# Four graph layers in one launch: the second gcn node stage scales rows by the degree's root only inside its norm, and the gin node stage stores from ScalarE

## The chip, the cores and the metric

The kernel runs on one core of a Trainium2 chip. The metric is the device time of one execution in microseconds. Before the change three timed executions took 5919.52, 5919.99 and 5924.05 us; the median is 5919.99.

## The reference, cut to what matters

`x` has 50,000 rows of 256 float32; `src` and `dst` are 50,000 edges, sorted by `dst`. Four layers follow each other, each added to its input and normalized over the row:

```python
edge_index = jnp.stack([src, dst])
x = _layernorm(x + _L0_gnn_ref(x, src, dst, W1, b1, W2, b2))           # gin
x = _layernorm(x + _L1_gnn_ref(x, edge_index, W1, W2))                 # gcn, two convolutions
x = _layernorm(x + _L2_gnn_ref(x, src, dst, edge_weight, W, b))        # two hops
x = _layernorm(x + _L3_gnn_ref(x, edge_index, weight, attn_l, attn_r)) # gat
# gin: (segment_sum(x[edge_col], edge_row) + x) @ W1 + b1, then @ W2 + b2
# gcn: two times segment_sum((h @ W)[src] * dinv[src] * dinv[dst], dst), self loops among the edges,
#      relu between them; dinv = 1 / sqrt(deg)
# _layernorm(x): (x - mean) / sqrt(var + 1e-5)
```

The gin stage of the kernel stores its normalized rows already multiplied by dinv (call them z1), which the gcn layer can then sum without weights. After the second gcn product p the layer needs, for each row, the norm of `z1 * root + p * dinv`, where `root` is the square root of the row's degree and `dinv` its reciprocal. The row `z1 * degree + p` is that row times `root`. Its norm is the same, if 1e-5 is multiplied by the degree as well: that is the identity the change uses.

## The kernel before, in words

Nodes lie on 128 partitions, 392 columns (T) on each; a tile is one column, 128 rows of 256 values, and a group (G) is 8 tiles, so that there are 49 groups. Each layer is an edge stage, which gathers rows by the edges' order and forms running sums into `runs`, and a node stage, which gathers for each node the end of its run and applies the weights. Stages follow each other behind a barrier of all engines; each has its own instruction streams, written out by hand.

`node_phase` (L1445) is the node stage of the kinds gin, gcn1, gcn2 and hop. Rings of 4 buffers (R) hold a group each of the gathered rows A, the loaded rows X, for gcn2 also Y (the rows z1), and the output O. PSUM rings of 4 hold transposed tiles (hT_ps) and products (out_ps). Per tile and in this order:

- GpSimd gathers a tile of A by an indirect DMA (L137; for gcn2 from group 4 on one that leaves out absent rows, L143). It may run 4 groups ahead, less half a group (L1516).
- VectorE adds A and X into h (`add`, L1686; for gcn2 L1689, where A is multiplied by 0 or 1 from the table `present`).
- TensorE transposes h (L1577), ScalarE copies the result (L1639), and TensorE multiplies it by the weights 2 tiles later (L1590; gin adds a bias by L1588).
- For gcn2, ScalarE multiplies the product by dinv, 3 tiles behind (`halve`, L1620), from columns 0 to 255 of the PSUM bank to columns 256 to 511.
- VectorE forms the output row 4 tiles behind (`residual`): gin adds X to the product (L1709), gcn2 adds Y times root to the halved product (L1705). One tile later `measure` takes the row's statistics (L1715).
- At tile 5 of the next group VectorE computes the variances of the group (`variance`, L1427 to L1433), ScalarE its root (L1614), and VectorE at tile 6 the scale and shift (L1438 to L1441).
- ScalarE norms the rows in place 15 tiles behind the additions (`norm`, L1609).

VectorE also copies, once a group, 8 columns of each table that the stage needs (`copy_factors`; for gcn2 present L1671, root L1673, dinv L1674) and, for gcn2, writes the columns 256 to 259 of O with the index of the next stage (L1700).

SyncE issues all loads and stores of a node stage from one stream. For each group g it waits for the sums of group g-4, loads X (gin in three DMAs, L1505 to L1507, since the node count does not fill the last partition; gcn2 in one, and then Y, L1536), waits for the norms of group g-3 and stores it (L1543). So load g+1 is issued behind the store of g-3:

Of the kernel before, what the change touches and what calls it, by code (L numbers as in the profile page):

```python
# [18 lines left out]
F32 = mybir.dt.float32  # L19
# [7 lines left out]
P = 128  # L27
# [1392 lines left out]
        step(*back(s.NG, s.NG % R, t, lag))  # L1420


def variance(e, chained, stats, small):

    mean2, diff, var = small[:, 0, :], small[:, 1, :], small[:, 2, :]  # L1427
    e.tensor_tensor(out=mean2, in0=stats[:, :, 1], in1=stats[:, :, 4], op=ALU.add)
    e.tensor_tensor(out=diff, in0=stats[:, :, 1], in1=stats[:, :, 4], op=ALU.subtract)
    chained(e.tensor_tensor(out=var, in0=stats[:, :, 2], in1=stats[:, :, 5], op=ALU.add))  # L1430
    chained(e.tensor_tensor(out=diff, in0=diff, in1=diff, op=ALU.mult))
    chained(e.scalar_tensor_tensor(out=var, in0=diff, scalar=D / 4.0, in1=var, op0=ALU.mult, op1=ALU.add))
    return e.tensor_scalar(var, var, 1.0 / D, EPS, ALU.mult, ALU.add)  # L1433


# [9 lines left out]
def node_phase(nc, c, name, kind, runs, end, x_in, out, weight, bias=None, y_in=None, ragged=0,  # L1445
# [14 lines left out]
    summed_in = kind in ("gin", "gcn1", "gcn2")  # L1460
    normed_out = kind in ("gin", "gcn2", "hop")
    RINGS = 4

    PRODUCT, KEEP, LEAD, NORM = 2, 3, 4, G + 7

    with ExitStack() as ctx:
# [5 lines left out]
        def ring(n, shape, dt, k=R):  # L1472
# [12 lines left out]
        out_ps = [ctx.enter_context(nc.psum_tensor(f"{name}_out_ps{b}", [P, 512], F32)) for b in range(RINGS)]  # L1485
        factored, added, turned, copied, multiplied, summed = (
            sem("factored"), sem("added"), sem("turned"), sem("copied"), sem("multiplied"), sem("summed"))
        halved, measured, chain, root_asked, root_done, factors, normed = (
            sem("halved"), sem("measured"), sem("chain"), sem("root_asked"), sem("root_done"),
            sem("factors"), sem("normed"))  # L1490
        got = got_semaphores(sem)
        loaded = [sem(f"loaded{b}") for b in range(R)]
        put = [sem(f"put{b}") for b in range(R)]
# [4 lines left out]
        def in_rows(view, g, full, dst, e, sm):  # L1498

            if not ragged:  # L1500
                e.dma_start(dst, tile_rows(view, g)).then_inc(sm, 16)
                return
            top = view[0:(P - 1) * T, :].rearrange("(p t) d -> p t d", t=T)
            rest = view[(P - 1) * T:s.N, :].rearrange("(p t) d -> p t d", p=1)
            e.dma_start(dst[0:112], tile_rows(top, g, 0, 112)).then_inc(sm, 16)  # L1505
            e.dma_start(dst[112:127], tile_rows(top, g, 112, 127)).then_inc(sm, 16)
            e.dma_start(dst[127:128], tile_rows(rest, g, 0, 1) if full else tile_rows(top, g, 126, 127)  # L1507
                        ).then_inc(sm, 16)

        with nc.Block(no_gpsimd_drain=True) as block:  # L1510
            @block.gpsimd
# [12 lines left out]
            @block.sync  # L1524
            def _(e):
                def load(g, b, full):
                    if not first(g):
                        if kind == "gcn1":
                            e.wait_ge(added, (g - R + 1) * G)
                        elif hop:  # L1530
                            e.wait_ge(turned, (g - R + 1) * G)
                        else:
                            e.wait_ge(summed, (g - R + 1) * G)
                    in_rows(x_in, g, full, X[b][:, :, :], e, loaded[b])
                    if Y:
                        e.dma_start(Y[b][:, :, :], tile_rows(y_in, g)).then_inc(loaded[b], 16)  # L1536

                def store(g, b):
                    if hop:
                        e.wait_ge(scored, g + 1)  # L1540
                        e.dma_start(tile_rows(scores, g), head[b][:, 2, :, :]).then_inc(put_scores[b], 16)
                    e.wait_ge(normed, (g + 1) * G)
                    e.dma_start(tile_rows(out, g), O[b][:, :, 0:D] if hop else O[b][:, :, :]  # L1543
                                ).then_inc(put[b], 16)

                def body(g, b, full=True):
                    load(g, b, full)
                    late = back(g, b, 0, 3 * G)
                    if late is not None:
                        store(late[0], late[1])  # L1550

                if sorter:
                    sorter.load(e)
                run_groups(e, s, body, ragged)
                if sorter:
                    e.wait_ge(sorter.loaded, 16)
                for k in (3, 2, 1):
                    store(NG - k, (NG - k) % R)
                for b in range(R):
                    e.wait_ge(put[b], 16 * uses(s, b))  # L1560
                    if hop:
                        e.wait_ge(put_scores[b], 16 * uses(s, b))
# [42 lines left out]
            def _(e):  # L1605
                def norm(g, b, t):
                    if t == 0:
                        e.wait_ge(factors, g + 1)
                    e.activation(O[b][:, t, 0:D], O[b][:, t, 0:D], ACT.Identity, scale=scale[b][:, t:t + 1],  # L1609
                                 bias=shift[b][:, t:t + 1]).then_inc(normed, 1)  # L1610

                def roots(g, b):
                    e.wait_ge(root_asked, g + 1)
                    e.activation(small[b][:, 3, :], small[b][:, 2, :], ACT.Sqrt).then_inc(root_done, 1)  # L1614

                def halve(g, b, t):
                    n = g * G + t
                    e.wait_ge(multiplied, n + 1)
                    e.wait_ge(factored, g + 1)
                    e.activation(out_ps[t % RINGS][:, D:2 * D], out_ps[t % RINGS][:, 0:D], ACT.Copy,  # L1620
                                 scale=factor[b][:, 0, t:t + 1]).then_inc(halved, 1)

                def rectify(g, b, t):
                    n = g * G + t
                    if t == 0 and not first(g):
                        e.wait_ge(put[b], (g - b) * (16 // R))
                    e.wait_ge(multiplied, n + 1)
                    e.wait_ge(factored, g + 1)
                    e.activation(O[b][:, t, :], out_ps[t % RINGS][:, 0:D], ACT.Relu,
                                 scale=factor[b][:, 0, t:t + 1]).then_inc(normed, 1)  # L1630

                def body(g, b):
                    for t in range(G):
# [6 lines left out]
                        late = back(g, b, t, KEEP)  # L1640
                        if late is not None and kind == "gcn1":
                            rectify(*late)
                        if late is not None and kind == "gcn2":
                            halve(*late)
                        if normed_out:
                            late = back(g, b, t, NORM)
                            if late is not None:
# [4 lines left out]
                if kind == "gin":  # L1652
                    e.activation(tables["root"][:, :], tables["degree"][:, :], ACT.Sqrt).then_inc(rooted, 1)
                run_groups(e, s, body)
                if kind in ("gcn1", "gcn2"):
                    behind(s, KEEP, rectify if kind == "gcn1" else halve)
                if normed_out:
                    for t in range(NORM):
                        if t == LEAD + 1:
# [4 lines left out]
            def _(e):  # L1664
                def copy_factors(g, b):

                    if kind == "gcn1" and not first(g):
                        e.wait_ge(normed, (g - R + 1) * G)
                    name = {"gin": "dinv", "gcn1": "dinv2", "gcn2": "dinv"}[kind]
                    if present is not None:  # L1670
                        e.tensor_copy(factor[b][:, 2, :], cols(present, g))  # L1671
                    if kind == "gcn2":
                        e.tensor_copy(factor[b][:, 1, :], cols(tables["root"], g))  # L1673
                    e.tensor_copy(factor[b][:, 0, :], cols(tables[name], g)).then_inc(factored, 1)  # L1674

                def add(g, b, t):
# [16 lines left out]
                def residual(g, b, t):  # L1693
# [2 lines left out]
                        e.wait_ge(put[b], (g - b) * (16 // R))  # L1696
                    if hop:
                        wait_rows(e, got, g, b, t)
                    if t == 0 and next_end is not None:
                        e.tensor_copy(O[b][:, :, D:OW], cols(next_end, g).unsqueeze(2).broadcast_to([P, G, H]))  # L1700
                    e.wait_ge(multiplied, n + 1)
                    ps = out_ps[t % RINGS][:, 0:PW]
                    if kind == "gcn2":
                        e.wait_ge(halved, n + 1)
                        e.scalar_tensor_tensor(out=O[b][:, t, 0:D], in0=Y[b][:, t, :],  # L1705
                                               scalar=factor[b][:, 1, t:t + 1], in1=out_ps[t % RINGS][:, D:2 * D],
                                               op0=ALU.mult, op1=ALU.add).then_inc(summed, 1)
                    else:
                        e.tensor_tensor(out=O[b][:, t, :], in0=ps, in1=(A if hop else X)[b][:, t, :],  # L1709
# [15 lines left out]

                def ask(g, b):
                    e.wait_ge(measured, (g + 1) * G)
                    variance(e, chained_from(g, [0]), stats[b], small[b]).then_inc(root_asked, 1)

                def finish(g, b):  # L1730
                    e.wait_ge(root_done, g + 1)
# [14 lines left out]
                def body(g, b):  # L1746
                    if summed_in:
                        copy_factors(g, b)
                    for t in range(G):
# [6 lines left out]
                        if normed_out:  # L1756
# [3 lines left out]
                            if back(g, b, 0, G) is not None:  # L1760
                                if t == LEAD + 1:
                                    ask(*back(g, b, 0, G)[:2])
                                if t == LEAD + 2:
                                    finish(*back(g, b, 0, G)[:2])

                if kind == "gin":
                    e.reciprocal(out=tables["dinv2"][:, :], in_=tables["degree"][:, :])
                    e.wait_ge(rooted, 1)
# [391 lines left out]
def gnn_stack(nc, a, out):  # L2160
# [6 lines left out]
    with ExitStack() as ctx:  # L2167
# [14 lines left out]
        def index_table(name):  # L2182
# [7 lines left out]
                  "fix_row": table("src_fix_row", I32, [P, 1]), "fix": table("src_fix", F32, [P, P])}  # L2190
        by_dst = {"unsorted": unsorted, "end": index_table("dst_end"), "other": index_table("dst_other"),
                  "same": table("dst_same", F32), "present": table("dst_present", F32), "degree": table("degree", F32),
                  "root": table("root", F32), "dinv": table("dinv", F32), "dinv2": table("dinv2", F32),
                  "fix_row": table("dst_fix_row", I32, [P, 1]), "fix": table("dst_fix", F32, [P, P])}
        edge_src, edge_dst = index_table("edge_src"), index_table("edge_dst")
        hop_index = index_table("hop_index")
# [58 lines left out]
```

## Time and profile before

| | |
|---|---|
| median of three timed runs | 5919.99 us |
| profiled execution | 5917.15 us, span 5915.5 us |
| busy: TensorE, VectorE, ScalarE, GpSimd | 3794.3, 4108.4, 3391.6, 4172.3 us |
| share of the span | 64%, 69%, 57%, 71% |
| bytes moved | 1432.80 MB, mean 242 GB/s |
| TensorE's mean granted clock | 0.823 of full speed |

The page's engine names are PE (TensorE's matmuls), PEld (its weight loads), DVE (VectorE), ACT (ScalarE), POOL (GpSimd) and SP (SyncE). Buffer numbers are left out of names, so gcn_n_O is O of either gcn node stage and has to be told apart by time or by line. "Idle before" is the idle time of the engine just ahead of an instruction, followed by what released it; with a wait for several semaphores this is inferred. The DMA share is the mean busy share of 16 DMA engines; packets that overlap on one engine can bring it above 1.

### The profile page before, as it was taken

What the parts mean: (1) busy time and instruction counts of PE and PEld (TensorE: products, weight loads), DVE (VectorE), ACT (ScalarE), POOL (GpSimd) and SP (SyncE); (2) the same over time, 40 slices, a digit from 0 to 9 for tenths busy, and PEclk for the clock granted to TensorE, in tenths of its full rate; (3) what the DMA queues carried; (4) which work ended last, traced back from release to release, by engine and by line L of the source; (5) the groups of instructions that cost most, each with busy time, mean ns of one, the idle gap of its engine ahead of it and who ended that gap; (6) DMA issues with size and microseconds to landing.
All of it is one profiled execution on the core that took longest, in us unless ns stands there. A gap on an engine that the chain in (4) does not pass through costs nothing. (4 is left out here: it accounts for less than half of the span.)

```text
span 5915.5 us, 90836 instructions
## 1 busy us (share of the span) xinstructions
PE 3794.3 (64%) x17737; PEld 2756.8 (47%) x17737; DVE 4108.4 (69%) x12091; ACT 3391.6 (57%) x8743; POOL 4172.3 (71%) x4331
## 2 busy tenths in 40 slices
PE   5664599910018881002888799989989995666665
PEld 1110277710017771001555577767777774444443
DVE  9777699967753336786998766656656665676676
ACT  9783366632335553323888755556656664655655
POOL 0777677757777776777776477767767776777775
PEclk9655699965559995556999999999999997888887
DMA  0666699956668885666888698888879994454554
GB/s 6 204 203 209 194 303 300 302 189 206 205 222 310 308 310 193 209 202 234 318 314 315 253 317 318 318 296 316 317 262 323 318 320 149 153 166 154 158 161 133
DMA packets 387706, 1432.80 MB, mean 242 GB/s; under 512 B 100152, under 2 KB 157028, under 8 KB 281300
## 3 DMA queue, kind: packets, MB, share of 16 engines
q1 hardware_dynamic: 186116, 934.88, 43.7%
q0 software_dynamic: 201424, 496.26, 27.9%
q14 instruction: 131, 1.07, 0.1%
q8 instruction: 35, 0.57, 0.0%
HBM read 881.97 MB, written 569.72 MB: 245 GB/s over the span
## 5 line engine op out<-in xcount | busy, mean ns | idle before, releaser
L137 POOL DMA_INDIRECT gcn_e_rows<-z,dst_other x784 | 759.0, 968 | 290.9 <-issue 216.9
L1310 PE MATMUL hop_e_out_ps<-w_hop,hop_e_hT 128*128 128x260 f32 x3136 | 836.9, 390 | 0.0
L1590 PE MATMUL gcn_n_out_ps<-w_gcn,gcn_n_hT 128*128 128x256 f32 x3136 | 818.6, 384 | 0.0
L1127 ACT ACTIVATE gcn_e_run<-gcn_e_run_ps 128x256 f32<-128x256 f32 x784 | 301.0, 384 | 717.2 <-DVE gcn_e_run_ps L1100 686.3
L1194 PE MATMUL gcn_e_carry<-gcn_e_run,dst_fix 128*128 128x256 f32 x4 | 2.4, 714 | 1026.0 <-ACT gcn_e_run L1127 1026.0
L137 POOL DMA_INDIRECT gin_e_rows<-in_x,src_other x392 | 384.5, 981 | 271.4 <-POOLq L113 152.3
L1310 PEld LDWEIGHTS hop_e_out_ps<-w_hop,hop_e_hT 128*128 128x128 f32 x3136 | 541.2, 193 | 64.2 <-ACT hop_e_hT L1342 6.9
L1590 PEld LDWEIGHTS gcn_n_out_ps<-w_gcn,gcn_n_hT 128*128 128x128 f32 x3136 | 542.4, 193 | 42.8 <-issue 0.2
L1100 DVE SCALAR_TENSOR_TENSOR gcn_e_run_ps<-gcn_e_run_ps,gcn_e_flag,gcn_e_rows 128x256 f32<-128x256 f32 x784 | 386.2, 493 | 251.7 <-DMA gcn_e_rows<-z,dst_other 213.5
L2020 PE MATMUL gat_out_ps<-w_gat,gat_hT 128*128 128x260 f32 x1568 | 531.4, 472 | 3.7 <-ACT gat_XT L2048 3.6
L137 POOL DMA_INDIRECT gcn_n_A<-runs,dst_end x424 | 411.8, 971 | 136.6 <-issue 119.7
L1639 ACT ACTIVATE gcn_n_hT<-gcn_n_hT_ps 128x256 f32<-128x256 f32 x784 | 300.9, 384 | 344.7 <-PE gcn_n_hT_ps L1577 344.3
L137 POOL DMA_INDIRECT hop_e_rows<-x,src_other x392 | 370.8, 946 | 178.2 <-issue 104.5
L1194 PEld LDWEIGHTS gcn_e_carry<-gcn_e_run,dst_fix 128*128 128x128 f32 x4 | 1.0, 310 | 1026.8 <-ACT gcn_e_run L1127 1026.8
L137 POOL DMA_INDIRECT gin_n_A<-runs,src_end x392 | 383.5, 978 | 131.5 <-issue 113.4
L143 POOL DMA_INDIRECT gcn_n_A<-runs,dst_end x360 | 369.3, 1026 | 140.9 <-issue 103.7
L137 POOL DMA_INDIRECT gat_A<-x,edge_dst x392 | 370.7, 946 | 136.3 <-issue 117.9
L137 POOL DMA_INDIRECT hop_n_A<-hops,src_end x392 | 370.9, 946 | 123.2 <-issue 106.3
L137 POOL DMA_INDIRECT hop_e_rows<-runs,hop_index x392 | 370.7, 946 | 123.2 <-issue 109.7
L137 POOL DMA_INDIRECT gat_L<-scores,edge_src x392 | 370.0, 944 | 119.4 <-issue 119.4
L2031 PE MATMUL gat_hT_ps<-ident,gat_A 128*128 128x128 f32 x784 | 198.2, 344 | 379.9 <-DMA gat_L<-scores,edge_src 379.8
L1577 PE MATMUL gcn_n_hT_ps<-ident,gcn_n_h 128*128 128x128 f32 x1568 | 323.7, 289 | 183.8 <-DVE gcn_n_h L1689 106.5
(371 smaller groups left out, 11320.3 us busy)
## 6 DMA issues: line engine op xcount, KB each, us to landing
gcn_n_X<-z SPq DMA_DIRECT2D x98, 1024.0 KB
runs<-gcn_e_run SPq DMA_DIRECT2D x96, 1024.0 KB
x<-gcn_n_O SPq DMA_DIRECT2D x49, 1040.0 KB
hop<-hop_e_made SPq DMA_DIRECT2D x49, 1040.0 KB
hop_e_first_made<-hop SPq DMA_DIRECT2D x49, 1040.0 KB
hops<-hop_e_made SPq DMA_DIRECT2D x49, 1040.0 KB
hop_n_X<-x SPq DMA_DIRECT2D x49, 1040.0 KB
z<-gin_n_O SPq DMA_DIRECT2D x49, 1024.0 KB
```

The source lines that it names most:

```text
L137: return e.indirect_dma_start(out=out, out_offset=None, in_=table, in_offset=bass.IndirectOffsetOnAxis(ap=index, axis=0))
L143: return e.indirect_dma_start(out=out, out_offset=None, in_=table, in_offset=bass.IndirectOffsetOnAxis(ap=index, axis=0), bounds_check=row ...
L1100: e.scalar_tensor_tensor(out=out, in0=before, scalar=flag[b][:, t:t + 1], in1=rows[b][:, t, :], op0=ALU.mult, op1=ALU.add).then_inc(summed, 1)
L1127: e.activation(run[b][:, t, :], run_ps[t % RUNS][:, 0:D], ACT.Copy).then_inc(copied, 1)
L1194: e.matmul(carry_ps[:, 0:D], tabs["fix"][:, :], run[(NG - 1) % R][:, G - 1, :], start=True, stop=True).then_inc(carried, 1)
L1310: last = e.matmul(out_ps[o][:, 0:WIDE], hT[t % RINGS][:, k, :], weight[:, k, :], start=(k == 0), stop=(k == KC - 1))
L1577: last = e.transpose(hT_ps[o][:, k, :], src[:, k * P:(k + 1) * P], c.ident[:, :])
L1590: last = e.matmul(dst, hT[o][:, k, :], weight[:, k, :], start=(k == 0 and bias is None), stop=(k == KC - 1))
L1639: e.activation(hT[o][:, :, :], hT_ps[o][:, 0:KC, :], ACT.Copy).then_inc(copied, 1)
L2020: last = e.matmul(out_ps[t % 2][:, 0:WIDE], hT[t % 2][:, k, :], weight[:, k, :], start=(k == 0), stop=(k == KC - 1))
L2031: last = e.transpose(hT_ps[t % 2][:, k, :], A[b][:, t, k * P:(k + 1) * P], c.ident[:, :])
```

## The change

In gcn2, `halve`, the copy of root and the wait for them are gone. The factor that `residual` multiplies Y by is now the degree, and the product is added unscaled from columns 0 to 255. The variance's last operation adds a row's EPS times degree from a new table `eps`, made once at the start of the stage by VectorE. The columns 256 to 259 of O are now written by ScalarE, ahead of the first norm of a group. In gin, each store is issued by ScalarE behind the last norm of its group, while SyncE issues only loads. The other kinds keep SyncE for both.

```diff
-def variance(e, chained, stats, small):
+def variance(e, chained, stats, small, eps=None):
...
+    if eps is not None:
+        return e.scalar_tensor_tensor(out=var, in0=var, scalar=1.0 / D, in1=eps, op0=ALU.mult, op1=ALU.add)
     return e.tensor_scalar(var, var, 1.0 / D, EPS, ALU.mult, ALU.add)
...
+    scalar_stores = kind == "gin"
...
+        def store(e, g, b):
+            if hop:
+                e.wait_ge(scored, g + 1)
+                e.dma_start(tile_rows(scores, g), head[b][:, 2, :, :]).then_inc(put_scores[b], 16)
+            e.wait_ge(normed, (g + 1) * G)
+            e.dma_start(tile_rows(out, g), O[b][:, :, 0:D] if hop else O[b][:, :, :]).then_inc(put[b], 16)
...
                     late = back(g, b, 0, 3 * G)
-                    if late is not None:
-                        store(late[0], late[1])
+                    if late is not None and not scalar_stores:
+                        store(e, late[0], late[1])
...
-                for k in (3, 2, 1):
-                    store(NG - k, (NG - k) % R)
+                if not scalar_stores:
+                    for k in (3, 2, 1):
+                        store(e, NG - k, (NG - k) % R)
...
                     if t == 0:
                         e.wait_ge(factors, g + 1)
+                        if next_end is not None:
+                            e.activation(O[b][:, t, D:OW], cols(next_end, g).unsqueeze(2).broadcast_to([P, G, H]), ACT.Copy)
                     e.activation(O[b][:, t, 0:D], O[b][:, t, 0:D], ACT.Identity, scale=scale[b][:, t:t + 1],
                                  bias=shift[b][:, t:t + 1]).then_inc(normed, 1)
+                    if t == G - 1 and scalar_stores:
+                        store(e, g, b)
...
-                def halve(g, b, t):
-                    n = g * G + t
-                    e.wait_ge(multiplied, n + 1)
-                    e.wait_ge(factored, g + 1)
-                    e.activation(out_ps[t % RINGS][:, D:2 * D], out_ps[t % RINGS][:, 0:D], ACT.Copy,
-                                 scale=factor[b][:, 0, t:t + 1]).then_inc(halved, 1)
...
-                        if late is not None and kind == "gcn2":
-                            halve(*late)
...
-                    name = {"gin": "dinv", "gcn1": "dinv2", "gcn2": "dinv"}[kind]
+                    name = {"gin": "dinv", "gcn1": "dinv2", "gcn2": "degree"}[kind]
...
-                    if kind == "gcn2":
-                        e.tensor_copy(factor[b][:, 1, :], cols(tables["root"], g))
...
-                    if t == 0 and next_end is not None:
-                        e.tensor_copy(O[b][:, :, D:OW], cols(next_end, g).unsqueeze(2).broadcast_to([P, G, H]))
...
-                        e.wait_ge(halved, n + 1)
                         e.scalar_tensor_tensor(out=O[b][:, t, 0:D], in0=Y[b][:, t, :],
-                                               scalar=factor[b][:, 1, t:t + 1], in1=out_ps[t % RINGS][:, D:2 * D],
+                                               scalar=factor[b][:, 0, t:t + 1], in1=ps,
                                                op0=ALU.mult, op1=ALU.add).then_inc(summed, 1)
...
-                    variance(e, chained_from(g, [0]), stats[b], small[b]).then_inc(root_asked, 1)
+                    variance(e, chained_from(g, [0]), stats[b], small[b],
+                             cols(tables["eps"], g) if kind == "gcn2" else None).then_inc(root_asked, 1)
...
+                if kind == "gcn2":
+                    e.tensor_scalar(tables["eps"][:, :], tables["degree"][:, :], EPS, None, ALU.mult).then_inc(eps_made, 1)
+                    e.wait_ge(eps_made, 1)
```

## Rows read from the trace of the kernel before

**Rows 1.** The page: the span, and each engine's busy time and share.
```profile
span 5915.5 us, 90836 instructions
PE 3794.3 (64%) x17737; PEld 2756.8 (47%) x17737; DVE 4108.4 (69%) x12091; ACT 3391.6 (57%) x8743; POOL 4172.3 (71%) x4331
```

**Rows 2.** Busy time by stretch; the last three columns are granted clock, DMA share, GB/s.
```profile
850.00:1150.00 300.00, 283.90 (x1594) 229.61 (x1593) 272.64 (x967) 201.06 (x484) 228.98 (x234) 1.00 1.02 302
1850.00:2200.00 350.00, 309.44 (x1647) 258.49 (x1648) 111.66 (x311) 205.25 (x548) 266.53 (x275) 0.98 0.86 307
2850.00:3050.00 200.00, 164.35 (x793) 113.13 (x794) 180.07 (x596) 162.75 (x413) 152.89 (x148) 1.00 0.87 313
3050.00:3300.00 250.00, 209.43 (x1012) 144.34 (x1012) 224.69 (x759) 207.25 (x527) 170.99 (x169) 1.00 0.86 315
```

**Rows 3.** Groups by line, gin, 850 to 1150: busy us, mean ns, idle before.
```profile
L137 POOL DMA_INDIRECT gin_n_A<-runs,src_end x234 | 229.3, 980 | 71.3 <-issue 66.8 <-DVE gin_n_h L1686 4.6
L1709 DVE TENSOR_TENSOR gin_n_O<-gin_n_out_ps,gin_n_X 128x256 f32<-128x256 f32 x228 | 95.4, 418 | 3.0
L1686 DVE TENSOR_TENSOR gin_n_h<-gin_n_A,gin_n_X 128x256 f32<-128x256 f32 x229 | 95.0, 415 | 19.6 <-DMA gin_n_X<-in_x 19.4
```

**Rows 4.** Groups by line, second gcn: 2850 to 3050 (two rows), then 3050 to 3300.
```profile
L1705 DVE SCALAR_TENSOR_TENSOR gcn_n_O<-gcn_n_Y,gcn_n_factor,gcn_n_out_ps 128x256 f32<-128x256 f32 x133 | 63.5, 477 | 15.1 <-PE gcn_n_out_ps L1590 15.1
L1673 DVE COPY gcn_n_factor<-root 128x8 f32 x17 | 5.1, 301 | 0.0
...
L1705 DVE SCALAR_TENSOR_TENSOR gcn_n_O<-gcn_n_Y,gcn_n_factor,gcn_n_out_ps 128x256 f32<-128x256 f32 x169 | 80.6, 477 | 19.4 <-PE gcn_n_out_ps L1590 19.3
L1620 ACT ACTIVATE gcn_n_out_ps<-gcn_n_out_ps,gcn_n_factor 128x256 f32<-128x256 f32 x168 | 75.1, 447 | 0.0
L1700 DVE CAST gcn_n_O<-src_end 128x32 f32 x21 | 6.6, 313 | 0.0
L1673 DVE COPY gcn_n_factor<-root 128x8 f32 x21 | 3.4, 164 | 0.0
```

**Rows 5.** Groups by line, GpSimd in the second gcn, 2850 to 3000.
```profile
L143 POOL DMA_INDIRECT gcn_n_A<-runs,dst_end x112 | 116.7, 1042 | 34.1 <-issue 28.3 <-DVE gcn_n_h L1689 5.8
```

**Rows 6.** Timeline, GpSimd's first gather after gin, first gcn, second gcn: idle in brackets.
```profile
1223.55 0.94 POOL L137 DMA_INDIRECT gcn_e_rows<-z,dst_other  x1 [38.84 <-POOLq L113]
...
2250.00 0.94 POOL L137 DMA_INDIRECT gcn_e_rows<-z,dst_other  x1 [13.87 <-POOLq L113]
...
3371.60 0.96 POOL L137 DMA_INDIRECT hop_e_rows<-x,src_other  x1 [59.07 <-POOLq L113]
```

**Rows 7.** Timeline of the second gcn: start us, duration us, engine, line, operation.
```profile
3047.69 0.38 ACT L1639 ACTIVATE gcn_n_hT<-gcn_n_hT_ps 128x256 f32<-128x256 f32 x1 [0.56 <-PE gcn_n_hT_ps L1577]
3047.97 0.45 ACT L1620 ACTIVATE gcn_n_out_ps<-gcn_n_out_ps,gcn_n_factor 128x256 f32<-128x256 f32 x1
...
3048.51 0.48 DVE L1705 SCALAR_TENSOR_TENSOR gcn_n_O<-gcn_n_Y,gcn_n_factor,gcn_n_out_ps 128x256 f32<-128x256 f32 x1 [0.39 <-PE gcn_n_out_ps L1590]
```

**Rows 8.** Timeline of gin, SyncE's queue (SPq) and one addition of VectorE.
```profile
987.26 0.38 SPq L1543 DMA_DIRECT2D z<-gin_n_O  x1
...
989.78 0.40 SPq L1507 DMA_DIRECT2D gin_n_X<-in_x  x1
...
999.32 0.43 DVE L1686 TENSOR_TENSOR gin_n_h<-gin_n_A,gin_n_X 128x256 f32<-128x256 f32 x1 [1.15 <-DMA gin_n_X<-in_x]
```

**Rows 9.** By tile: min/median/max ns, first and last start; then a wait, a group by line.
```profile
L1686 DVE TENSOR_TENSOR gin_n_h<-gin_n_A,gin_n_X x392: 398/409/499, 692.5 to 1206.7; 128x256 f32<-128x256 f32 x196
L1686 DVE TENSOR_TENSOR gcn_n_h<-gcn_n_A,gcn_n_X x392: 410/424/498, 1744.1 to 2238.4; 128x256 f32<-128x256 f32 x196
L1689 DVE SCALAR_TENSOR_TENSOR gcn_n_h<-gcn_n_A,gcn_n_factor,gcn_n_X x392: 459/469/544, 2770.1 to 3353.9; 128x256 f32<-128x256 f32 x196
  DMA gcn_n_Y<-z: 8.8, 1
...
L1767 DVE RECIPROCAL dinv<-degree 128x392 f32<-128x392 f32 x1 | 2.6, 2602 | 6.7 <-PEq L113 6.7
```

More of the change, by code:

```diff
@@ L1487, in node_phase @@
             sem("factored"), sem("added"), sem("turned"), sem("copied"), sem("multiplied"), sem("summed"))
-        halved, measured, chain, root_asked, root_done, factors, normed = (
-            sem("halved"), sem("measured"), sem("chain"), sem("root_asked"), sem("root_done"),
-            sem("factors"), sem("normed"))
+        measured, chain, root_asked, root_done, factors, normed = (
+            sem("measured"), sem("chain"), sem("root_asked"), sem("root_done"), sem("factors"), sem("normed"))
+        eps_made = sem("eps_made") if kind == "gcn2" else None
         got = got_semaphores(sem)
@@ L1536, in load @@
                         e.dma_start(Y[b][:, :, :], tile_rows(y_in, g)).then_inc(loaded[b], 16)
[L1538 to L1544, printed above, removed]
                 def body(g, b, full=True):
@@ L1608, in norm @@
                         e.wait_ge(factors, g + 1)
+                        if next_end is not None:
+                            e.activation(O[b][:, :, D:OW], cols(next_end, g).unsqueeze(2).broadcast_to([P, G, H]), ACT.Copy)
                     e.activation(O[b][:, t, 0:D], O[b][:, t, 0:D], ACT.Identity, scale=scale[b][:, t:t + 1],
                                  bias=shift[b][:, t:t + 1]).then_inc(normed, 1)
+                    if t == G - 1 and scalar_stores:
+                        store(e, g, b)
                 def roots(g, b):
@@ L1630, in rectify @@
                                  scale=factor[b][:, 0, t:t + 1]).then_inc(normed, 1)
+                    if t == G - 1 and scalar_stores:
+                        store(e, g, b)
                 def body(g, b):
@@ L1654, in _ @@
                 run_groups(e, s, body)
-                if kind in ("gcn1", "gcn2"):
-                    behind(s, KEEP, rectify if kind == "gcn1" else halve)
+                if kind == "gcn1":
+                    behind(s, KEEP, rectify)
                 if normed_out:
@@ L2192, in gnn_stack @@
                   "same": table("dst_same", F32), "present": table("dst_present", F32), "degree": table("degree", F32),
-                  "root": table("root", F32), "dinv": table("dinv", F32), "dinv2": table("dinv2", F32),
+                  "root": table("root", F32), "eps": table("eps", F32), "dinv": table("dinv", F32), "dinv2": table("dinv2", F32),
                   "fix_row": table("dst_fix_row", I32, [P, 1]), "fix": table("dst_fix", F32, [P, P])}
```

## The prediction

> **What bounds the kernel now.** I read the page first [rows 1]. No engine is busy for more than 71% of the span, so the shares settle nothing; the kernel is a row of stages with different limits. The profiled execution took 5917.15 us around a span of 5915.5; the median of the three timed runs is 5919.99, which is 2.84 above it. I sum against the first and add 2.84 at the end. The diff touches two stages, the gin node stage (about 682 to 1223 us) and the second gcn node stage (about 2762 to 3371 us).
>
> The view by stretch [rows 2] sets four stretches beside each other: gin, the first gcn node stage (untouched, a yardstick), and two of the second gcn. A group is 8 tiles. Gin: 229 additions and 234 gathers in 300 us [rows 3], so VectorE takes 10.48 us a group and GpSimd 10.26. Second gcn: 133 residuals in 200 us, then 169 in 250 [rows 4], so 12.03 and 11.83, mean 11.92; GpSimd issues 112 gathers in the first 150 us, where little holds it, 10.71 a group [rows 5]. In both stages VectorE falls behind the gathers. The ends of the stages show it [rows 6]: from its last gather to its next, GpSimd stands idle 59.07 us at the second gcn and 38.84 at gin, but 13.87 at the first gcn.
>
> What holds VectorE in the second gcn: it is busy 90% (224.69 of 250), and ahead of the residual (L1705) it is idle 15.1 us in the one stretch and 19.4 in the other, 0.115 us a tile, 0.92 a group [rows 4]. The view names PE as the releaser. The timeline speaks for another [rows 7]: ScalarE's halving (L1620) runs from 3047.97 to 3048.42, and the residual starts at 3048.51 after 0.39 idle. The halving itself comes behind ScalarE's copy of a later tile, which had waited 0.56 for a transpose. The halving writes the tile of PE's product, so the name alone can't tell the two apart.
>
> What holds it in gin: the addition waits for X, 19.4 us in 300, 0.68 a group [rows 3]. SyncE issues store g-4 at 987.26 and only then X of group g, the last of three loads at 989.78; the addition that opens a group at 999.32 had waited 1.15 us [rows 8]. The store waits for ScalarE's norms, 15 tiles behind the additions, so X is asked for 10 tiles before it is needed.
>
> **Second gcn, part by part.** Removed on ScalarE: 392 halvings of 0.447 us, 3.6 us a group on an engine busy 83%. They bring time only through the wait, 0.92 a group off VectorE's path. Nothing new stands there: the residual needs the product, and gin, with the same lags and a busier PE (95%), has next to no wait at its residual, 3.0 us over 228 [rows 3].
> Removed on VectorE: the copy of root and the cast of next_end, 0.164 and 0.313 us long [rows 4]. Small operations overlap their neighbours, so the two are worth between 0 and 0.48 a group; I take 0.16. In the first stretch, where GpSimd issues most densely, the same copy takes 0.301 [rows 4]: one copy less is another 0.14 there. So 12.03 - 0.91 - 0.16 - 0.14 = 10.82, and 11.83 - 0.92 - 0.16 = 10.75.
> GpSimd's own 10.71 stands right behind, and the transfers behind that: a share of 0.87 over 12.03 us is 10.5 us of engine time a group, 0.86 over 11.83 is 10.2. Three limits so close together cost a little more than the largest: I take 10.8. Of the 49 groups the first is startup: 47.5 x (11.92 - 10.8) = 53 us. The lower bound is VectorE without any idle time: 224.69 us for 169 tiles is 10.64 a group, less 0.16, so 10.48 and 68 us; the other end is rival C.
>
> Added: on ScalarE the broadcast of next_end once a group. Its nearest row is the same cast on VectorE, 0.313 [rows 4], against 3.6 freed; it is bare only in the drain, 0.3 us or nothing. On VectorE the product of degree and EPS, 128x392, once: a reciprocal of that width takes 2.6 us, the dearest it can be, and it lies under the 8.8 us that the first addition waits for Y [rows 9]. The variance's last operation changes its form on the same 8 columns, the residual reads its PSUM bank at another column: neither has a reason to cost or gain.
>
> **Gin, part by part.** Moved: 49 stores from SyncE to ScalarE. SyncE's load of X then waits only until the sums of group g-4 are done, 20 tiles before the need instead of 10, 26 us instead of 13. The wait for X goes: 10.48 - 0.68 = 9.80 a group, less than GpSimd's 10.26. Late next is the gather. VectorE ends the stage 22.0 us behind the last gather's end (1206.7 against 1223.55 - 38.84 = 1184.7) [rows 6, 9]; as it loses 0.22 a group, it began some 11 behind. Now it wins 0.46 a group, 22 us over 48 groups, so it catches up. How close: in the first gcn, at GpSimd's pace with the same traffic, the last addition starts 2.3 us behind (2238.4 against 2236.1). I take 5 us, as the queues share the engines here: 17 us won. That GpSimd waited 4.6 us for additions [rows 3] is mostly its usual gap between gathers: nothing.
>
> Paid on ScalarE: a store's issue of 0.38 us [rows 8] and the end of its own last norm, about 0.5 us a group. ScalarE is busy 201 of 300 us, so 3.4 us of each 10.3 are free. Behind the store stand the next copy of hT and with it PE's product, which is emitted after two more transposes, so with over a tile of slack. It is bare only in the drain, between the last norms: 1 us. Gin gives 16 net; bounds 0 and 19.
>
> At this place the Trainium skill, "DMA: Bandwidth & Descriptors", section "Issuing engines are not separate DMA queues", speaks against the change: issuing from several engines saves only the sequencer's time, since all of it runs on the same 16 DMA engines. By that rule alone the gin edit gives nothing.
>
> Sum: 5917.15 - 53 - 16 = 5848; plus 2.84: **5851 us**.
>
> **The rivals.**
> B, gin gains nothing: X is late because the DMA engines are full, not because it is asked for late, and full they stay. For it: a share of 1.02 in gin against 0.86 in the first gcn at the same rate [rows 2]. Against it: the first gcn moves 307 GB/s with room left. 5851 + 16 = 5867. The page's rule comes to the same time.
> C, transfers take the bound in the second gcn: 314 GB/s at 11.92 us becomes 347 at 10.8, more than any stretch of [rows 2]. Gin's traffic takes 20% more engine time per byte than the first gcn's (1.02/302 against 0.86/307). All of that here makes 10.35 into 12.4, and the edit gains nothing; half makes 11.3. Then 47.5 x 0.5 = 24 us are lost: 5875. Against it: SyncE issues the store, X and Y in one go, and Y delays one addition in the whole stage [rows 9].
> D, the releaser is as named: VectorE waits for PE, and does so without the halving too. Then only the small operations count, 0.16 x 48 = 8: 5920 - 8 - 16 = 5896. Against it stands the 0.09 us between the halving's end and the residual [rows 7].
> E, slower: in gin the store's issue holds ScalarE, because it queues behind SyncE's loads. Up to 3.4 us a group that costs nothing; beyond it the gin period grows. The gain of the second gcn is used up at 10.48 + 53/48 = 11.6 us a group, a block of 4.7 us; at 11.9 the time is 5920 - 53 + 68 = 5935. Against it: SyncE's own issues, one behind another, took 0.38 and 0.40 [rows 8].
>
> **How the numbers follow.** A measurement of this kernel can tell about 0.2%, 12 us, from no change. Chances: forecast 0.57 (its own range 5834 to 5862), B 0.16, C 0.16, D 0.06, E 0.05. The range of 8 in 10 takes in B and C up to 5882 and goes down to 5834, where most of the lower bounds are used. Faster: all but E and a sliver, 0.93; same 0.02; slower 0.05.
>
> **What would show it.** Right: in the second gcn next to no idle time before the residual, about 10.8 us a group, and GpSimd idle some 20 us at the stage's end instead of 59; in gin no wait for X, a wait for the gathers late in the stage, and GpSimd idle about 22 us at its end instead of 39. Wrong: additions of the second gcn waiting for X or Y, or a share near 1.0 with a period over 11 (C); the residual still waiting, now for PE in truth (D); gin's period unchanged and its wait now at A (B); ScalarE idle behind its DMA issues (E).

## The result and the profile after

The changed kernel takes 5853.81 us (median of four runs, 5853.1 to 5855.13) against 5920.02: a ratio of 0.9885, 95% interval 0.9871 to 0.99. That is 66 us faster; the forecast was 5851 in a range of 5834 to 5882. The profiled execution took 5854.49 us around a span of 5852.8.

(A slip in the diff shown ahead of the prediction: ScalarE's broadcast writes `O[b][:, :, D:OW]`, all tiles of the group at once, not `O[b][:, t, D:OW]`. It runs once a group, as described.)

Below, a stage's length runs from its first gather to the next stage's first gather, both read from GpSimd's timeline. That takes in the drain and leaves out every other stage. Each length comes from one profiled execution of a kernel. Gin went from 541.5 to 529.9 us, the second gcn from 610.0 to 555.3, and 54.7 + 11.7 = 66.4. The two profiled executions themselves differ by 5915.5 - 5852.8 = 62.7 us: the stages that the change does not touch took 3.7 us longer in the second, so the match of 66.4 with the 66 of the medians is in part chance.

From the page of the changed kernel: the span, the busy times, and the DMA queue (q10) that is new.

```profile
span 5852.8 us, 89655 instructions
PE 3756.8 (64%) x17737; PEld 2746.5 (47%) x17737; DVE 4081.3 (70%) x11994; ACT 3263.4 (56%) x8400; POOL 4180.9 (71%) x4331
q10 hardware_dynamic: 7056, 51.38, 2.2%
```

ScalarE lost 128 us of work, TensorE 38 and VectorE 27, and GpSimd gained 9. VectorE's 27 us are less than half of what was won in time, and TensorE has no operation less (17737 in both). The time fell mainly because idle time went, as the busy time by stretch shows: gin, then two stretches of the second gcn, in the columns of [rows 2].

```profile
850.00:1150.00 300.00, 289.77 (x1633) 233.78 (x1632) 275.39 (x992) 206.01 (x497) 228.74 (x234) 1.00 1.02 306
...
2820.00:3020.00 200.00, 172.46 (x881) 126.02 (x879) 189.02 (x628) 134.00 (x331) 154.29 (x150) 1.00 0.94 346
3020.00:3200.00 180.00, 156.67 (x799) 115.58 (x799) 171.08 (x563) 121.20 (x300) 139.53 (x133) 1.00 0.94 345
```

In the second gcn VectorE is now busy 95% of the time instead of 90%, and the traffic rose from 313 to 346 GB/s. The groups by line name what went and what came (gin 850 to 1150, then the second gcn 2820 to 3020):

```profile
L137 POOL DMA_INDIRECT gin_n_A<-runs,src_end x234 | 228.9, 978 | 71.3 <-issue 63.4 <-DVE gin_n_h L1685 7.9
L1685 DVE TENSOR_TENSOR gin_n_h<-gin_n_A,gin_n_X 128x256 f32<-128x256 f32 x234 | 97.8, 418 | 19.1 <-DMA gin_n_A<-runs,src_end 18.2 <-PE gin_n_hT_ps L1581 0.2
L1706 DVE TENSOR_TENSOR gin_n_O<-gin_n_out_ps,gin_n_X 128x256 f32<-128x256 f32 x234 | 97.7, 418 | 0.6
...
L143 POOL DMA_INDIRECT gcn_n_A<-runs,dst_end x150 | 155.4, 1036 | 45.7 <-issue 42.1 <-DVE gcn_n_h L1688 3.7
L1688 DVE SCALAR_TENSOR_TENSOR gcn_n_h<-gcn_n_A,gcn_n_factor,gcn_n_X 128x256 f32<-128x256 f32 x147 | 69.9, 476 | 6.5 <-DMA gcn_n_Y<-z 4.5 <-DVE gcn_n_factor L1673 0.9
L1702 DVE SCALAR_TENSOR_TENSOR gcn_n_O<-gcn_n_Y,gcn_n_factor,gcn_n_out_ps 128x256 f32<-128x256 f32 x146 | 69.4, 475 | 0.0
```

Against [rows 3]: gin's addition no longer waits for X but for A, the gathered rows, and does 234 tiles in 300 us, as many as GpSimd gathers. VectorE has caught up with the gathers. Against [rows 4]: the residual's idle time, 15.1 us, is 0.0, and 147 tiles in 200 us are 10.88 us a group. In its place the addition waits 4.5 us for Y, which it did not before.

The ends of the stages, against [rows 6] and [rows 9]: GpSimd's first gather after gin and after the second gcn, and then from the view by tile the last gathers and additions of each.

```profile
1210.95 0.94 POOL L137 DMA_INDIRECT gcn_e_rows<-z,dst_other  x1 [26.25 <-POOLq L113]
...
3307.24 0.96 POOL L137 DMA_INDIRECT hop_e_rows<-x,src_other  x1 [30.42 <-POOLq L113]
...
L137 POOL DMA_INDIRECT gin_n_A<-runs,src_end x392: 942/946/1244, 681.1 to 1183.8; - x196
L1685 DVE TENSOR_TENSOR gin_n_h<-gin_n_A,gin_n_X x392: 400/414/492, 692.6 to 1193.5; 128x256 f32<-128x256 f32 x196
...
L143 POOL DMA_INDIRECT gcn_n_A<-runs,dst_end x360: 994/999/1307, 2792.5 to 3275.8; - x180
L1688 DVE SCALAR_TENSOR_TENSOR gcn_n_h<-gcn_n_A,gcn_n_factor,gcn_n_X x392: 459/472/543, 2760.4 to 3290.1; 128x256 f32<-128x256 f32 x196
```

GpSimd's last gather of gin starts at 1183.8 in both kernels; only what comes behind it is shorter. The last addition starts 9.7 us after it instead of 22.9. In the second gcn GpSimd itself finishes sooner after its first gather, since VectorE seldom holds it back (5.2 us of waits for additions in the stage, against 37.8), and the last addition follows it by 14.3 us instead of 42.4.

### The profile page after: what moved, and what is told of

It reads as the page before. It is cut to its first block and busy times, and to the rows that moved or that the text cites. A ratio compares the mean times of both kernels' runs of the same rounds, so it can differ in the third digit from the quotient of the medians.

```text
span 5852.8 us, 89655 instructions
## 1 busy us (share of the span) xinstructions
PE 3756.8 (64%) x17737; PEld 2746.5 (47%) x17737; DVE 4081.3 (70%) x11994; ACT 3263.4 (56%) x8400; POOL 4180.9 (71%) x4331
## 5 line engine op out<-in xcount | busy, mean ns | idle before, releaser
L1594 PE MATMUL hop_n_out_ps<-w_hop_x,hop_n_hT 128*128 128x260 f32 x1568 | 418.0, 389 | 21.0 <-DVE hop_n_O L1706 16.6
```

The source lines that it names most:

```text
L1594: last = e.matmul(dst, hT[o][:, k, :], weight[:, k, :], start=(k == 0 and bias is None), stop=(k == KC - 1))
```

## The experiments

The experiments were measured in three series, in which the kernel before had medians of 5920.06, 5921.27 and 5922.08 us. Medians are compared within a series where they lie a few microseconds apart, and stage lengths beside them. A stage length, from one execution each, has its own spread. The second gcn, where its code was that of the changed kernel and its loads full, took 555.2 to 556.2 us in five traces. Gin took 528.3 to 535.8 us in seven with its stores from ScalarE and its loads as in the changed kernel, and 541.5 to 544.1 in three with the old order of requests and the old loads. So a few microseconds between two single traces of gin show nothing.

**The parts alone.**

```diff
-    scalar_stores = kind == "gin"
+    scalar_stores = False
```

> The changed kernel with gin's stores back on SyncE: the gcn2 part alone. If the two parts add up (theory), the time is 5853.8 + 12 = 5866 us, the second gcn stage takes 555 us from its first gather to the next stage's as in the changed kernel, and gin shows its wait for X again and 39 us of idle GpSimd at its end. Rival, the parts help each other (what gin's stage leaves in the queues or in the clock changes the later stage): the second gcn stage differs by more than 3 us from 555.

Measured: 5870.84 us (5864.11 to 5873.03), ratio 0.9914 (0.9899 to 0.9929). The second gcn took 556.2 us, gin 544.1 with 30.2 us of waiting for X and GpSimd idle 42.5 us at the end. The second gcn part stands by itself: 53.8 us won alone, 54.7 beside the other part. The median lies 5 us above the expected 5866, which gin's longer stage explains in part.

The other part is the kernel before, with only `if t == G - 1 and scalar_stores: store(e, g, b)` behind the norm and no store on SyncE in gin:

> The kernel before with gin's stores issued by ScalarE, nothing else. Theory: 12 us faster, 5908 us, all of it in gin (530 us instead of 541.5), with GpSimd idle 26 us at the stage's end. Rival B (the DMA engines are full and issuing from another engine gives nothing): 5920, gin at 541 us.

Measured: 5910.88 us, eleven runs (5904.38 to 5925.76), ratio 0.9984 (0.9975 to 0.9993). Gin took 535.8 us, at the long end of its kind, and the second gcn 610.1, unchanged. The gain in gin is there, but smaller than the expected 12: 9 us by the medians and 6 in the profiled execution. By the medians the two parts give 49 + 9 = 58 us of the 66, so that they add up is shown for the second gcn and not for gin. From that profile, the same two ends:

```profile
1219.94 0.94 POOL L137 DMA_INDIRECT gcn_e_rows<-z,dst_other  x1 [31.16 <-POOLq L113]
...
3370.32 0.96 POOL L137 DMA_INDIRECT hop_e_rows<-x,src_other  x1 [59.09 <-POOLq L113]
```

**Was it the halving that VectorE waited for, or the product, as the view named it?** The halvings keep ScalarE busy, but nobody waits for them:

```diff
-                        e.wait_ge(halved, n + 1)
                         e.scalar_tensor_tensor(out=O[b][:, t, 0:D], in0=Y[b][:, t, :],
-                            scalar=factor[b][:, 1, t:t + 1], in1=out_ps[t % RINGS][:, D:2 * D],
+                            scalar=factor[b][:, 1, t:t + 1], in1=ps,
...
-                    e.activation(out_ps[t % RINGS][:, D:2 * D], out_ps[t % RINGS][:, 0:D], ACT.Copy,
+                    e.activation(spare[t % 4][:, :], c.zero_rows[:, :], ACT.Copy,
                                  scale=factor[b][:, 0, t:t + 1]).then_inc(halved, 1)
```

> The kernel before, where ScalarE's 392 halvings of the second gcn stage still run at their place with their wait for the product, but read constant zeros and write a spare tile in SBUF; the residual takes the unscaled product and waits for the product only. The output rows are therefore not scaled by dinv before the norm. It parts ScalarE's load from VectorE's wait. Theory (VectorE waited for the halving): most of the gain comes, the idle time before the residual falls to about 0 and the period from 11.92 to about 11 us, 5920 - 43 = 5877 us. Rival D (VectorE waits for the product itself): the idle time stays and the time is 5920. Second rival (ScalarE's load counts by itself, since the copies of hT come late behind it): the idle time before the residual stays at about half and the time lies at 5895 or above.

Measured: 5873.28 us (5868.89 to 5875.59), ratio 0.992 (0.9905 to 0.9935). The second gcn took 559.7 us instead of 610.0. The groups by line of this kernel, 2850 to 3050:

```profile
L1621 ACT ACTIVATE gcn_n_spare<-zero_rows,gcn_n_factor 128x256 f32<-128x256 f32 x146 | 73.4, 503 | 0.0
L1690 DVE SCALAR_TENSOR_TENSOR gcn_n_h<-gcn_n_A,gcn_n_factor,gcn_n_X 128x256 f32<-128x256 f32 x146 | 69.3, 475 | 8.1 <-DMA gcn_n_Y<-z 7.3 <-DVE gcn_n_factor L1675 0.2
L1705 DVE SCALAR_TENSOR_TENSOR gcn_n_O<-gcn_n_Y,gcn_n_factor,gcn_n_out_ps 128x256 f32<-128x256 f32 x146 | 69.2, 474 | 0.0
```

ScalarE's spare operation takes 0.503 us, longer than the halving's 0.447, and yet VectorE's wait is gone, 0.0. So VectorE had waited for the halving, and the time that ScalarE spends on such an operation cost nearly nothing. The run also takes away the halving's own reading and writing of PSUM; what these cost beside the wait was not tried by itself. The stage is shorter by 610.0 - 559.7 = 50.3 us, over 49 groups 1.03 each; the wait's own row had shown 0.92. The view named the wrong releaser; halving and product write the same PSUM tile, which is the likely reason.

**The two small operations.** The changed kernel with them back on VectorE:

```diff
+                    if kind == "gcn2":
+                        e.tensor_copy(factor[b][:, 1, :], cols(tables["root"], g))
                     e.tensor_copy(factor[b][:, 0, :], cols(tables[name], g)).then_inc(factored, 1)
...
+                    if t == 0 and next_end is not None:
+                        e.tensor_copy(O[b][:, :, D:OW], cols(next_end, g).unsqueeze(2).broadcast_to([P, G, H]))
...
-                            e.activation(O[b][:, :, D:OW], cols(next_end, g).unsqueeze(2).broadcast_to([P, G, H]), ACT.Copy)
```

> The changed kernel with the two small operations of the second gcn stage back on VectorE (the copy of root, whose result nobody reads, and the cast of next_end; ScalarE's broadcast is gone). Theory (VectorE's own work is the limit there, both cost it 0.16 us a group and disturb GpSimd a little): 8 to 15 us slower than the changed kernel, 5862 to 5869. Rival (GpSimd or the transfers limit the stage now, VectorE has room): within 3 us of 5853.8.

Measured: 5858.47 us (5854.31 to 5859.77); the second gcn took 560.2 us against 555.3. That is 4.9 us, 0.10 a group, outside the 1 us by which the traces of the changed stage differ, and between both expectations: work given back to VectorE lengthens the stage, but by a third to two thirds of what I had put. In the trace GpSimd's last gather starts no later after its first (520.5 us against 523.9), and the last addition lies 22.6 us behind it instead of 14.3. Together with the run before this accounts for the stage: 50.3 + 4.9 = 55.2 against 54.7.

**Gin: the second engine, or the order of requests?** The stores stay on SyncE, one group later. They then stand behind a later load, and X is asked for about 18 tiles ahead without ScalarE issuing anything:

```diff
-    scalar_stores = kind == "gin"
+    scalar_stores = False
+    STORE = 4 if kind == "gin" else 3
...
-                    late = back(g, b, 0, 3 * G)
+                    late = back(g, b, 0, STORE * G)
```

> The changed kernel, but gin's stores are SyncE's again, each issued one group later: behind load g comes the store of g-4 instead of g-3, so that X is asked for about 18 tiles ahead (before: 10, with ScalarE's stores: 20). It asks whether gin's gain comes from the order of requests or from the second issuing engine. Theory (the order): as the changed kernel, 5854, no wait for X in gin, gin's stage 530 to 536 us. Rival (the stores' own queue is what helps): the wait for X comes back, 5866 to 5871, gin at 541 to 544.

Measured: 5859.18 us (5853.55 to 5860.98); gin took 530.5 us, as with ScalarE's stores. Its addition, 850 to 1150, waits for A and not for X:

```profile
L1686 DVE TENSOR_TENSOR gin_n_h<-gin_n_A,gin_n_X 128x256 f32<-128x256 f32 x233 | 97.2, 417 | 19.2 <-DMA gin_n_A<-runs,src_end 18.6 <-PE gin_n_hT_ps L1582 0.4
```

The order is what gains. Neither a second engine nor a second queue is needed. Its median lies 3 to 5 us above the changed kernel's in other series (5856.25 and 5853.81); in its trace both stages together are 1.3 us longer than in the changed kernel's, so most of that lies elsewhere.

**Was it the uneven split of X?** Gin's X comes in three DMAs of 112, 15 and 1 partitions. Two even ones (112 and 16), in the kernel before and in the changed one:

```diff
-            e.dma_start(dst[112:127], tile_rows(top, g, 112, 127)).then_inc(sm, 16)
-            e.dma_start(dst[127:128], tile_rows(rest, g, 0, 1) if full else tile_rows(top, g, 126, 127)
-                        ).then_inc(sm, 16)
+            e.dma_start(dst[112:128], tile_rows(top, g, 111, 127)).then_inc(sm, 16)
```

> The kernel before with the same two even loads of X in gin (last 16 partitions get their neighbours' rows). Theory (X came late because it was asked for only 10 tiles ahead): the wait for X, 28 us in the whole stage, stays above half, and the time falls by less than 6: 5914 to 5920. Rival (X came late because of the slow third DMA and its one engine): the wait goes, and with it all that moving the stores won, 5908 or less.

Measured: 5918.17 us (5912.6 to 5923.6), ratio 0.9994 (0.9985 to 1.0004). The wait for X fell only from 28.2 to 25.3 us in the stage, and gin took 537.3 us instead of 541.5. Nine tenths of the wait stay, so the third DMA does not explain it. Whether it costs anything is open: the medians can't be told apart, and the 4 us in gin come from one trace.

> The changed kernel with gin's X loaded by two DMAs (112 and 16 partitions) instead of three (112, 15 and 1); the last 16 partitions get their neighbours' rows, so the output of those partitions is wrong. It asks what keeps VectorE 9 us behind the last gather in gin, where 5 were forecast. Theory (the uneven split loads some DMA engines more, and gin's high share of 1.02 comes from there): the share falls towards 0.9, the lag of the last addition falls from 8.8 us towards 3, 3 to 6 us faster: 5848 to 5851. Rival (the share is from the traffic's mix, not from the split): share, lag and time stay, 5854.

Measured: 5859.48 us (5855.88 to 5860.08). The share in gin went from 1.02 to 0.99, the lag of the last addition from 9.7 to 7.6 us, the stage from 529.9 to 528.1. The changed kernel itself, run again, had a lag of 7.2 and a stage of 528.4, so none of this is a gain. The split is not where the high share comes from, and the expected 5848 to 5851 us were missed.

**What limits the second gcn now: the waits for Y.** Two ways to ask for Y earlier, stores from ScalarE there too, and stores from SyncE one group later:

```diff
-    scalar_stores = kind == "gin"
+    scalar_stores = kind in ("gin", "gcn2")
```

> The changed kernel with the second gcn stage's stores issued by ScalarE as well. Additions there now wait for Y, 17.3 us in the stage. Theory (the same order problem as in gin: Y is asked for only 10 tiles ahead, behind the store): the wait for Y goes but for the 8.4 at the start; 3 to 8 us faster, 5846 to 5851. Rival C (the transfers themselves are at their limit at 346 GB/s): the waits only move to the gathers, the time stays within 3 us of 5854.

> The changed kernel, where SyncE issues each store of the second gcn stage one group later, so that X and Y are asked for 18 tiles ahead; gin as changed. Theory (order alone): as with stores from ScalarE in that stage (550.9 us from its first gather to the next stage's, against 555.3), no wait for Y after the start, 4 us faster than the changed kernel in the same call. Rival (a queue of its own is needed): 555 us, the wait for Y stays at 15 to 17 us.

The stores from ScalarE: 5851.33 us (5847.22 to 5855.61), the second gcn at 550.9 us, and the wait for Y down to 8.3. The time alone fits the theory and rival C equally, so in the last series the changed kernel and this one ran again beside the stores a group later:

> The changed kernel once more, as the yardstick on this chip for the runs of this call: 5854 us within 4.

> The changed kernel with the second gcn's stores from ScalarE as well, once more and beside the changed kernel, since the first time its 2.5 us against it were within the spread. Theory (Y asked for earlier): 3 to 5 us faster than the changed kernel in the same call, the second gcn at 551 us. Rival (no difference): within 1.5 us.

| kernel, same series | median us (range) | ratio to before (95%) | second gcn, us |
|---|---|---|---|
| changed kernel | 5856.25 (5854.41 to 5858.29) | 0.989 (0.9873 to 0.9906) | 555.2 |
| stores of gcn2 from ScalarE | 5849.42 (5846.84 to 5853.0) | 0.9877 (0.986 to 0.9893) | 550.1 |
| stores of gcn2 a group later | 5848.29 (5846.2 to 5851.79) | 0.9874 (0.9858 to 0.9891) | 548.7 |

Both take the wait for Y back to the 8.4 us of the startup and gain 5 to 6.5 us in the stage, 6.8 and 8.0 by the medians. The ranges of the four runs each don't overlap with the changed kernel's of the table, so these versions are faster than both kernels of the case, by some 0.1%.

**And the traffic itself?** From group 4 on, 16 partitions of gin's first X load and of Y, no instruction moved:

```diff
-            e.dma_start(dst[0:112], tile_rows(top, g, 0, 112)).then_inc(sm, 16)
+            few = 112 if first(g) else 16
+            e.dma_start(dst[0:few], tile_rows(top, g, 0, few)).then_inc(sm, 16)
...
-                        e.dma_start(Y[b][:, :, :], tile_rows(y_in, g)).then_inc(loaded[b], 16)
+                        few = P if first(g) else 16
+                        e.dma_start(Y[b][0:few, :, :], tile_rows(y_in, g, 0, few)).then_inc(loaded[b], 16)
```

> The changed kernel, where from group 4 on gin's first X load and the second gcn's Y load bring only 16 partitions instead of 112 and 128; the rest of the buffers keeps old rows, so the output is wrong. It takes about 0.9 MB a group of traffic from each of the two stages and leaves every instruction in place. Theory for gin (gathers wait behind full queues, which keeps VectorE 9.7 us behind the last gather): the wait for A falls from 38 us to the startup's 16, the lag to 3 or 4 us, the stage from 530 to about 524. Theory for the second gcn (VectorE limits it, the transfers do not): the waits for Y go, the stage falls only to about 551 us. Rival C (transfers limit the second gcn): it falls by 15 us or more, to 540.

Measured: 5849.87 us (5848.47 to 5851.71). Busy time by stretch (gin, second gcn), then GpSimd's group by line in the second gcn (2850 to 3050), gin's last gather and last addition, and its wait for A in the whole stage:

```profile
850.00:1150.00 300.00, 290.35 (x1637) 235.06 (x1635) 275.07 (x997) 207.30 (x498) 228.65 (x235) 1.00 0.77 229
2850.00:3050.00 200.00, 175.62 (x896) 129.16 (x894) 192.45 (x637) 136.02 (x337) 154.33 (x150) 1.00 0.88 263
...
L143 POOL DMA_INDIRECT gcn_n_A<-runs,dst_end x150 | 155.2, 1035 | 45.7 <-issue 44.5 <-DVE gcn_n_h L1690 1.2
...
L137 POOL DMA_INDIRECT gin_n_A<-runs,src_end x392: 942/946/1238, 682.8 to 1186.1; - x196
L1687 DVE TENSOR_TENSOR gin_n_h<-gin_n_A,gin_n_X x392: 401/413/497, 693.3 to 1192.6; 128x256 f32<-128x256 f32 x196
  DMA gin_n_A<-runs,src_end: 36.2, 46
```

The second gcn took 550.4 us with 263 GB/s and 550.9, 550.1 and 548.7 with the full 348 or so and Y asked for in time. So a quarter less traffic gives nothing that an earlier request does not give. VectorE is busy 192 of 200 us. But GpSimd, too, waits for almost nothing here: its 150 gathers in 200 us are 10.67 us a group, VectorE's 149 additions 10.74. (With whole loads and Y in time both did 150.) In these four kernels the last gather starts 521.3 to 522.0 us after the first. Which of the two engines limits the stage now is therefore not shown. The number of bytes is ruled out, though the DMA share itself fell no further than 0.88. In gin my expectation failed. The wait for A stayed at 36.2 us, the last addition starts 6.5 us behind the start of the last gather and not 3 or 4, and the stage took 527.2 us and not 524. The wait for A need not be a price: VectorE needs less time a group than GpSimd and must wait for somebody. Against the three kernels of the same series with full loads (7.2 to 7.9 us, stage 528.3 to 528.8) little is won at the stage's end.

## Why the prediction held, and which terms were off

The sum was 53 us for the second gcn and 16 for gin; the profiles give 54.7 and 11.7. The two mechanisms were right. That the total lies within 3 us of the forecast is in part luck, since terms inside it were off both ways.

- **Second gcn, the period.** Forecast 10.8 us a group, measured 10.88 and 10.75 (147 tiles in 200 us, 134 in 180). The removed wait was the mechanism, and rival D falls by the run with the halving aside. Inside the term two errors cancelled, and that is luck: the wait was worth 50 us and not the 0.92 x 47.5 = 44 of its row, and the small operations with their disturbance of GpSimd 5 and not the 9 that the 53 us left to them.
- **No new wait there: missed.** Nothing was to wait for X or Y. Additions now wait for Y, 17.3 us in the stage against 8.8. Rival C saw the place, but named the wrong cause: it is not the capacity of the engines (346 GB/s became 263 with no further gain) but how late Y is asked for. From Y's request to the addition that opens its group the median is 11.5 us in the kernel before, 10.8 in the changed one, and 21.3 with the stores a group later, where the wait is gone. It costs 5 to 6.5 us, not 24. I had found this very pattern in gin and did not apply it to the other stage.
- **GpSimd's idle time at the end of the second gcn: missed in size.** Forecast some 20 us, measured 30.42. The drain behind the last addition is 17 us in both kernels (3290.1 to 3307.24, 3353.9 to 3371.60), and a VectorE slightly slower than GpSimd arrives 14 us behind. The forecast of the time did not use that number.
- **Gin.** X's wait went and VectorE caught up, as forecast. From the last of X's three requests to the addition the median is 9.5 us before and 25.0 after, where I had counted 13 and 26. The mis-sized term is the lag at the end: I took 5 us behind the end of the last gather and measured 8.8, which is 4 us and nearly the whole difference of 16 and 11.7. It was not chance in one trace: in eight traces with X asked for early and full loads as in the changed kernel the lag is 6.2 to 13.7 us, never 5, and it moves gin's gain by several microseconds from run to run. The yardstick was at fault. The first gcn repeats its 2.3 us (2.1 to 3.0 in 13 of 14 traces, 4.5 in the other), but there VectorE is busy only 111.66 of 350 us [rows 2] and can close up behind the last gather, while in gin it is busy 275 of 300. That this is the reason was not tried.
- **Rival B** falls: asked for earlier, X is in time at 306 GB/s. The rule of the Trainium skill, "DMA: Bandwidth & Descriptors", section "Issuing engines are not separate DMA queues", agrees with the traces in what it says, since SyncE alone, storing a group later, does as well (gin at 530.5 against 529.9 us). The mistake would have been to conclude from it that nothing can be won by moving a store: a queue is also an order, and the store's wait stood in front of the load.
- **Rival E** falls. From the timeline of the changed kernel, the store on ScalarE's queue and the copy behind it:

```profile
1010.29 0.34 ACTq L1519 DMA_DIRECT2D z<-gin_n_O  x1
1010.80 0.39 ACT L1642 ACTIVATE gin_n_hT<-gin_n_hT_ps 128x256 f32<-128x256 f32 x1 [0.67 <-PE gin_n_hT_ps L1581]
```

The issue takes 0.34 us, where I had 0.38 with 3.4 us of room (0.39 at most over all 49 stores), and here it ends (1010.63) before the next copy starts (1010.80), which waits for TensorE's transposes and not for the issue.
- **The added operations.** The EPS table takes 0.37 us once, under an 8.44 us wait; the broadcast 0.220 us a group on ScalarE; the variance's last operation 0.167 us. All nothing, as put.

## What to carry to other kernels

When a load waits in the same queue behind a store whose data comes late in the pipeline, the load is asked for as late as that store: count in tiles from the request to the need, and look for every stage with the same queue. A store issued one group later repairs it without a second engine. A releaser's name in a view is a tile's name; where two engines write one tile, the times of both decide which it was.

## What the hardware showed unexpectedly

VectorE keeps a distance from the gathers in gin even with X there in time, while gathers of the edge stages land in a median of 2.8 us in the kernel before. Over gin's last 300 tiles the median from a gather's end to its addition was 7.9 to 12.8 us in the eight traces with X asked for early and full loads, and 5.2 us with the light loads, at a DMA share of 0.77 instead of 1.00 to 1.02. So lighter loads shorten it in the stage, though hardly at its end. What makes up the rest stays open; the stores, whole in that run, were not tried. A high DMA share does not mean that a stage is bound by its transfers: gin at 1.02 ran at GpSimd's pace, and 25% less traffic made it 1 to 2 us shorter than in the kernels of the same series, which is inside its spread.
